# Axial attention block: transposes moved behind the projections and the compression, outputs stored in halves

**Trace summary.** How to read it: one execution, slowest core, us unless ns; L and a number is a source line. 1 busy time by engine, 2 the same in 40 slices (tenths; PEclk the granted TensorE clock), 3 DMA queues, 4 the chain that set the end, 5 groups by cost and what they waited for, 6 DMA issues and landing times.

```text
span 1843.6 us, 52238 instructions
## 1 busy us (share of the span) xinstructions
PE 1787.9 (97%) x18208; PEld 1646.4 (89%) x18208; DVE 1468.5 (80%) x2110; ACT 1222.3 (66%) x2396; POOL 733.5 (40%) x568
## 2 busy tenths in 40 slices
PE   7888999999999999999999999999999999999998
PEld 5777899999999999999999999999999999999887
DVE  5767787888888887878787888888887888788865
ACT  4656676767767676767676767767676767676731
POOL 1241434344434343444434344434343444434343
PEclk9999999999999999999999999999999999999999
DMA  4111111112121212121211111121212121212111
GB/s 133 41 37 32 60 53 58 59 52 65 55 65 51 68 45 75 45 75 45 69 50 59 60 51 65 55 65 54 65 45 75 45 75 45 74 45 67 41 61 50
DMA packets 54272, 107.23 MB, mean 58 GB/s; under 512 B 7632, under 2 KB 27088, under 8 KB 54224
## 3 DMA queue, kind: packets, MB, share of 16 engines
q1 hardware_dynamic: 54080, 106.56, 18.0%
q10 hardware_dynamic: 144, 0.02, 0.0%
HBM read 80.86 MB, written 25.69 MB: 58 GB/s over the span
## 4 chain that ended last, share of the span: by engine, by line
PE 90%; DVE 7%; issue 1%; DMA 1%; POOL 1%; ACT 0%; SPq 0%; DVEq 0%; ACTq 0%; POOLq 0%
PE ps_mlp L368 11%; PE ps_mlp L370 11%; PE ps_mlp L369 11%; PE ps_s L408 11%; PE ps_z L441 8%; PE ps_z L423 6%; PE ps_z L368 6%; PE ps_z L370 6%; PE ps_z L369 6%; PE ps_s L368 6%; PE ps_s L370 4%; PE ps_s L369 4%; DVE z_lo L882 1%; DVE prob L865 1%; DVE score L842 1%
## 5 line engine op out<-in xcount | busy, mean ns | idle before, releaser
L683 ACT ACTIVATE z_hi<-ps_z 128x448 fp32r<-128x448 f32 x448 | 207.4, 549 | 264.1 <-PE ps_z L441 261.4
L1055 POOL TENSOR_TENSOR x_lo<-xs,x_hi 128x448 fp32r<-128x448 f32 x112 | 189.6, 1693 | 398.4 <-DVE x_hi L836 398.4
L647 ACT ACTIVATE u<-ps_s,u_bias 128x448 f32<-128x448 f32 x448 | 273.3, 652 | 26.4 <-PE ps_s L370 26.3
L368 PE MATMUL ps_z<-z_hi,o_lo 128*128 128x224 f32 x896 | 256.1, 286 | 5.7 <-DVE z_lo L882 5.7
L882 DVE TENSOR_TENSOR z_lo<-ps_z,z_hi 128x448 fp32r<-128x448 f32 x448 | 247.6, 615 | 1.0 <-ACT z_hi L683 1.0
L369 PE MATMUL ps_z<-z_lo,o_hi 128*128 128x224 f32 x896 | 247.2, 276 | 0.0
L370 PE MATMUL ps_z<-z_hi,o_hi 128*128 128x224 f32 x896 | 246.5, 275 | 0.0
L842 DVE TENSOR_TENSOR score<-ps_s,rel 120x896 f32<-120x896 f32 x112 | 122.3, 1092 | 124.5 <-PE ps_s L408 124.4
L408 PEld LDWEIGHTS ps_s<-xs,u 128*56 128x56 f32 x7168 | 196.4, 133 | 22.7 <-issue 16.2
L1060 POOL TENSOR_TENSOR xt_lo<-xt,xt_hi 128x512 fp32r<-128x512 f32 x112 | 145.5, 1300 | 172.7 <-ACT xt_hi L659 172.7
L408 PE MATMUL ps_s<-xs,u 128*56 128x56 f32 x7168 | 211.0, 217 | 0.0
(11 more groups left out here) (139 smaller groups left out, 4769.4 us busy)
## 6 DMA issues: line engine op xcount, KB each, us to landing
xs<-xseq SPq DMA_DIRECT2D x112, 224.0 KB, 2.7
xt<-xtok SPq DMA_DIRECT2D x224, 112.0 KB
x_tail<-xtail SPq DMA_DIRECT2D x53, 448.0 KB, 3.4
out<-net SPq DMA_DIRECT2D x53, 448.0 KB, 2.5
xs<-xtail SPq DMA_DIRECT2D x3, 448.0 KB, 3.9
out<-u SPq DMA_DIRECT2D x3, 448.0 KB, 2.7
ay<-wq SPq DMA_DIRECT2D x2, 256.0 KB, 4.1
ay<-wk SPq DMA_DIRECT2D x2, 256.0 KB, 4.6
```

The costliest lines, as they stand in the source:

```text
L368: mm(ps, w_lo, a_hi, start=first, stop=False)
L647: nc.scalar.activation(u[:, :, h, :], ps_un[h % 2][:, 0:BLK].rearrange("p (s i) -> p s i", i=L), ACT.Identity, bias=u_bias[:, br, h:h + 1] ...
L683: nc.scalar.activation(weighed(z_hi, buf, 2 * hs + kk, sq), weighed_ps(kk, sq), ACT.Copy).then_inc(made, 1)
L1055: nc.gpsimd.tensor_tensor(x_lo[:, hs, :], xs[:, hs, :], x_hi[:, hs, :].bitcast(F32), ALU.subtract).then_inc(xlo_made, 1)
```

**Old kernel.**

| | before |
|---|---|
| median of 3 runs | 1847.4 us (1845.01 to 1857.69) |
| profiled execution, time / span | 1845.38 us / 1843.6 us |
| PE busy | 1787.9 us (97%) |
| DVE busy | 1468.5 us (80%) |
| ACT busy | 1222.3 us (66%) |
| POOL busy | 733.5 us (40%) |
| mean granted TensorE clock, share of full speed | 0.993 |
| chain that ended last | PE 90%, DVE 7%, issue 1%, DMA 1%, POOL 1% |

**Computes.**

```python
def _mha(x, qw, qb, kw, kb, vw, vb, pw, pb, rel):
    q = _conv1x1(qw, qb, x).transpose(0, 2, 1, 3).reshape(Bx, Hx, NH, HD, Wx)   # 4 heads of 128, rows of 56
    k = ...                                                                     # the same with kw, kb
    v = ...
    att = jnp.einsum('bhndi,bhndj->bhnij', q, k) * HD ** (-0.5)
    bias = rel[:, idx].reshape(NH, L, L)
    att = jax.nn.softmax(att + bias[None, None], axis=-1)
    out = jnp.einsum('bhnij,bhndj->bhnid', att, v)
    out = out.reshape(Bx, Hx, Wx, NH * HD).transpose(0, 3, 1, 2)
    return _conv1x1(pw, pb, out) + x

ax, ay = jnp.split(x, 2, axis=1)
ax = _mha(ax, ...)
ay = _mha(ay.transpose(0, 1, 3, 2), ...).transpose(0, 1, 3, 2)
net = _conv1x1(cp_w, cp_b, jnp.concatenate([ax, ay], axis=1)) * ls1[None] + x
h = jax.nn.gelu(_conv1x1(m1_w, m1_b, net), approximate=False)
return _conv1x1(m2_w, m2_b, h) * ls2[None] + net
```

**Patch.** On TensorE the transposes of an even half-phase move behind the fourth projection, and those of an odd one behind both projections and the compression, so that both stand directly ahead of the scores. The compression moves between the odd half-phase's two projections and goes through its two output tiles one after the other. ScalarE's copies follow the same order. On VectorE the row products of the softmax's second part move behind the output's second addition, and the addition to the net moves from the next phase to the end of the odd half-phase. The two halves of an output block are stored by two transfers with a semaphore each.

```diff
--- before.py
+++ after.py
@@ -154,7 +154,7 @@
         xt_in = [sem("xt0_in"), sem("xt1_in")]
         tail_in = sem("tail_in")
         late_in = sem("late_in")
-        stored = sem("stored")
+        stored = [sem("stored0"), sem("stored1")]
 
         xhi_made = [sem("xhi0_made"), sem("xhi1_made")]
         xlo_made = sem("xlo_made")
@@ -287,9 +287,10 @@
                 sp.dma_start(dst[:, :, :].rearrange("p t n -> p (t n)"), src).then_inc(sem_in, 16)
 
             def store(c, buf):
-                sp.wait_ge(out_made, 2 * c + 4)
-                dst = out[bass.ds(c, 1)].rearrange("b p n -> p (b n)")
-                sp.dma_start(dst, buf.rearrange("p t n -> p (t n)")).then_inc(stored, 16)
+                for t in range(T):
+                    sp.wait_ge(out_made, 2 * c + 3 + t)
+                    dst = out[bass.ds(c, 1), :, t * BLK:(t + 1) * BLK].rearrange("b p n -> p (b n)")
+                    sp.dma_start(dst, buf[:, t, :]).then_inc(stored[t], 16)
 
             br0, pair0 = attended(0)
             load_weights(br0, (0, 1), qk_in[br0])
@@ -351,9 +352,11 @@
                 if c + 2 < BLOCKS:
                     sp.wait_ge(net_made, 2 * c + 2)
                     load_tail(c + 2, x_tails[c % 2], (tail_in, late_in)[c % 2])
-                sp.wait_ge(stored, 16 * c + 16)
+                for t in range(T):
+                    sp.wait_ge(stored[t], 16 * c + 16)
                 store(c, nets[(c - FIRST + 1) % 2])
-            sp.wait_ge(stored, 16 * (BLOCKS + 1))
+            for t in range(T):
+                sp.wait_ge(stored[t], 16 * (BLOCKS + 1))
 
         @block.tensor
         def _(pe):
@@ -476,13 +479,13 @@
             def compress(c):
                 for t in range(T):
                     pe.wait_ge(out_made, 2 * c + 1 + t)
-                for i in range(T):
-                    pe.wait_ge(cpinhi_made, 2 * c + 3 + i)
-                    pe.wait_ge((cpinlo_x_made, cpinlo_y_made)[i], c + 1)
-                    for t in range(T):
+                for t in range(T):
+                    for i in range(T):
+                        if t == 0:
+                            pe.wait_ge(cpinhi_made, 2 * c + 3 + i)
+                            pe.wait_ge((cpinlo_x_made, cpinlo_y_made)[i], c + 1)
                         last = compress_part(ps_mlp[t], t, i, mo[:, 0:2], mo[:, 2:4])
-                        if i == T - 1:
-                            last.then_inc(cp_done, 1)
+                    last.then_inc(cp_done, 1)
 
             def expand_tile(c, ps, t, hi, lo):
                 for i in range(T):
@@ -539,9 +542,9 @@
                     project(s, 0, prev[0], 2, 1 - buf)
                 if c is not None and known(c):
                     expand(c - 1, (2, 3))
-                probs_t(s + 1)
                 if prev is not None:
                     project(s, 0, prev[0], 3, 1 - buf)
+                probs_t(s + 1)
 
                 s = 2 * q + 1
                 if later is not None:
@@ -558,14 +561,13 @@
                 if c is not None and known(c):
                     contract(c - 1, 1)
                 project(s, 1, cur[0], 0, buf)
+                if c is not None and not (isinstance(c, int) and c == FIRST):
+                    compress(c)
+                project(s, 1, cur[0], 1, buf)
                 if later is not None:
                     probs_t(s + 1)
-                project(s, 1, cur[0], 1, buf)
-                if c is not None:
-                    if isinstance(c, int) and c == FIRST:
-                        late_compress(c)
-                    else:
-                        compress(c)
+                if isinstance(c, int) and c == FIRST:
+                    late_compress(c)
 
             def late_compress(c):
                 if c > FIRST:
@@ -749,9 +751,9 @@
                 if c is not None and known(c):
                     hidden(c - 1, 2, ps_mlp[0])
                     hidden(c - 1, 3, ps_mlp[1])
-                probs_hi(s + 1)
                 if prev is not None:
                     project_out(s, 3, *prev)
+                probs_hi(s + 1)
                 if c is not None and known(c):
                     nc.scalar.activation(warm[:, :], cols[:, 0:1], ACT.Exp)
 
@@ -773,9 +775,9 @@
                         columns_hi(q + 2, 0)
                     rows_hi(q + 1, 1)
                 project_out(s, 0, *cur)
+                project_out(s, 1, *cur)
                 if later is not None:
                     probs_hi(s + 1)
-                project_out(s, 1, *cur)
 
             br0 = attended(0)[0]
             query_weights_out(0, br0)
@@ -827,7 +829,8 @@
             dve.sem_inc(hidhi_made, 3)
             dve.sem_inc(hidlo_a_made, 1)
             dve.sem_inc(out_made, 2)
-            dve.sem_inc(stored, 16)
+            for t in range(T):
+                dve.sem_inc(stored[t], 16)
 
             def columns_hi(q, hs):
                 dve.wait_ge(xs_in[hs], 16 * q + 16)
@@ -852,6 +855,10 @@
                                         ALU.subtract).then_inc(shifted, 1)
 
             def softmax_b(s):
+                row_sums(s)
+                row_products(s)
+
+            def row_sums(s):
                 dve.wait_ge(exped, s + 1)
                 rows_of = expd[:, :, :].rearrange("p h (n j) -> p (h n) j", j=L)
                 nc.vector.tensor_reduce(row_sum[:, :], rows_of, AX_X, ALU.add).then_inc(summed, 1)
@@ -859,6 +866,9 @@
                 if known(s):
                     dve.wait_ge(prob_made, s)
                 nc.vector.reciprocal(row_rec[:, :], row_sum[:, :]).then_inc(inverted, 1)
+
+            def row_products(s):
+                rows_of = expd[:, :, :].rearrange("p h (n j) -> p (h n) j", j=L)
                 dve.wait_ge(inverted, s + 1)
                 if known(s):
                     dve.wait_ge(pt_done, 2 * s)
@@ -904,7 +914,7 @@
             def add_net(c, dst, banks, stores, hi):
                 for t in range(T):
                     dve.wait_ge(cp_done, 2 * c + t + 3)
-                    dve.wait_ge(stored, stores)
+                    dve.wait_ge(stored[t], stores)
                     held = tail_arrived(dve, c)
                     nc.vector.scalar_tensor_tensor(out=dst[:, t, :], in0=banks[t][:, 0:BLK],
                                                    scalar=cp_bias[:, t:t + 1], in1=held[:, t, :],
@@ -946,8 +956,6 @@
 
             def phase(q, cur, later, c=None, buf=0):
                 s = 2 * q
-                if c is not None and known(c):
-                    add_net(c - 1, nets[0], ps_mlp, 16 * c, mo[:, 0:2])
                 softmax_a(s + 1, cur[0])
                 weighed_lo(s, 0, buf)
                 softmax_b(s + 1)
@@ -975,9 +983,13 @@
                     else:
                         split_cpin_y(c, hid, mo[:, 0:2], mo[:, 2:4])
                 if later is not None:
-                    softmax_b(s + 1)
+                    row_sums(s + 1)
                 if c is not None and known(c):
                     add_out(c - 1, 1, nets[0], ps_mlp)
+                if later is not None:
+                    row_products(s + 1)
+                if c is not None and not late:
+                    add_net(c, nets[0], ps_mlp, 16 * c + 16, mo[:, 0:2])
                 if later is not None:
                     probs_lo(s + 1)
 
```

**Predicted.** TensorE, busy 97% of the span, was taken to set the end, so only its losses between groups could be gained. Sum: 1847.4 - 14 - 8, about 1826 us, range 1807 to 1847.

**Outcome.** The edit saved 2.3% of the run time.

| | before | after |
|---|---|---|
| median | 1847.47 us (6 runs, 1845.01 to 1857.69) | 1805.86 us (6 runs, 1802.71 to 1809.43) |
| profiled execution, time / span | 1845.38 / 1843.6 us | 1809.43 / 1806.5 us |
| PE busy | 1787.9 us (97%) | 1770.6 us (98%) |
| DVE busy | 1468.5 us (80%) | 1477.1 us (82%) |
| ACT busy | 1222.3 us (66%) | 1217.2 us (67%) |

The changed kernel takes 0.9768 of the time before (95% interval 0.9745 to 0.9791), 41.6 us less. The profiled spans differ by only 37.1 us, because the profiled execution of the changed kernel (1809.43 us) was the slowest of its six and that of the kernel before (1845.38 us) near its fastest. No matmul was taken out, so these 37.1 us were time between matmuls, or matmuls that followed each other more slowly.

A forecast was written before the change was run, and what follows sets the result against it.

The forecast's parts named there:

- The short wait in the full phases: Odd half-phases: 0.28 us lost between the first projection and the transposes should go, 51 x 0.28 = 14 us.
- The long waits of the first phases: Phases without the tail's filler: transposes wait 23.3 us in 12 waits; at most 16 us to gain, half counted, 8 us.
- The earlier addition to the net lies off the path: VectorE's addition to the net, moved earlier, only lets the compression's banks empty sooner; no gain counted.
- the bad case: ScalarE's projection outputs and VectorE's additions delay low parts; 112 weighings wait 0.4 us each, about 1870 us; slower by over 1%: 0.10.
- The split store lies off the path: Storing an output block in two transfers only lets the compression's banks empty sooner; no gain counted.
- The new danger: From transposes to weighing only the scores cover, 1.01 plus 1.87 us; first pair ready with about half a microsecond left.
- No wait in the even half-phases: TensorE in even half-phases: no wait seen that the change could remove, so no gain counted.

**Why the prediction was too small.**

The change was forecast to gain about 21 us (1826 us, down to 1807); it gained 41.6. The main cause: TensorE no longer waits for VectorE's probabilities ahead of the transposes. In the six first phases, which have no expansion and contraction between their matmuls, this gave 18.8 us of the profiled span, 14.1 of them idle time and 4.7 a higher clock. In the 49 full phases it gave the larger part, 0.27 us, of the 0.41 us that each became shorter (20.3 us in all). The new order in the first phases alone took 1826.0 us, that in the full phases alone 1825.8, and the two ratios to before multiply to the whole. What makes it hold is VectorE's earlier addition to the net: without it the same kernel takes 1870.6 us.

- **The short wait in the full phases, 0.28 us in 51 phases, 14 us.** Right in place and size: the distance from the projection's last matmul to the odd transposes went from 0.37 to 0.11 us in the mean of 49 phases, 13.0 us in all, and the later place of the row products did no harm (the probabilities were done 2.70 us ahead of the transposes). (What made the probabilities late was GpSimd: VectorE's product takes 1.09 us alone and 1.58 us beside GpSimd's subtraction. In a run of the kernel before that started it 0.5 us earlier beside the same subtraction it ended no earlier, and the kernel took 1851.1 us against 1849.5.) But the sum left out what else became shorter in a full phase, 0.15 us or 7.3 us in all: the compression's matmuls follow each other a little faster (twelve take 2.21 us up to the start of the last one instead of 2.26), so do those of the first contraction (2.21 instead of 2.23) and the odd transposes (0.72 instead of 0.75), and the rest, 0.04 us, is spread over the other groups. The reason for these was not tested.
- **The long waits of the first phases, of 16 us only 8 counted, because the wait could come back at the weighing.** This step failed most. At most 16 us was about right for the waiting itself: TensorE's waits for the probabilities fell from 21.9 to 6.4 us. The halving was wrong: nothing came back at the weighing, and 1.4 us came back ahead of projections, so that TensorE's idle time there fell by 14.1 us. And the term had no place for the clock: the same 1689 matmuls of this stretch took 144.2 us at a mean granted clock of 0.93 before and 139.6 us at 0.96 after; with the new order in the first phases alone they took 135.7 us at 0.99, and that stretch became 22.2 us shorter. Before, the clock fell to the lower of its two levels (1.2 and 2.4 GHz) five times there, each time during or right behind a wait for the probabilities of 1.3 to 3.1 us. The Trainium skill ("TensorE: Matmul & The Clock Gate", section "HAM oscillation — how this bites in real kernels") describes a kernel in which a wait between groups of matmuls, there for a DMA, brings the clock back to the lower level each time. The trace agrees in kind, with waits for VectorE; not every wait here was followed by a fall (thirteen waits, five falls).
- **"The earlier addition to the net lies off the path."** Wrong, though the forecast time did not suffer from it. It is off the path only where it now stands. With it put back at the head of the next phase, the queries (the next phase's products on TensorE, which write the bank that the scores came in) waited 61.2 us in 49 times for VectorE to empty that bank, and the kernel took 1870.6 us. With TensorE's order alone, and VectorE as before, it took 1869.1 us for the same reason (55.5 us in 49 waits). The forecast named 1870 us as the bad case, but by another way, the weighing.
- **The split store lies off the path.** Right: with one store the kernel took 1806.8 us.
- **The new danger, low parts of the probabilities too late for the weighing.** Rightly held to be small: in the changed kernel the first pair is ready about 0.6 us before the weighing starts, where half a microsecond was forecast.
- **No wait in the even half-phases.** Right: they take 14.3 us in both.

The end of the kernel, behind the last scores, took 2.2 us longer in the profiled execution of the changed kernel (113.5 us). Three traces with TensorE's old order there showed 111.4 to 113.7 us, five with the new one 112.6 to 116.5, so nothing can be put down to the change.

**What to carry to other kernels.**

When a step on the busiest engine waits for a chain on another, put independent work ahead of it. Do not halve the wait on suspicion: whether it comes back is decided by how long the step's next use is covered, which the trace shows, so count it in full where that cover is long enough. Then go through the other engine's list: a task that used to fill its idle time may now stand between the late step and the next one on the path, and has to move ahead, into the new idle time. An early phase without filler work deserves its own term in the sum, for its waits cost clock as well.

**What the runs showed of the hardware.**

- VectorE's row product, 120 x 896 elements with two inputs in on-chip memory (SBUF), takes 1.09 us alone. Started beside a GpSimd subtraction it takes 1.4 to 2.2 us, and it ended 0.94 or 0.95 us behind GpSimd's end in all 164 such cases of three traces; started 0.5 us earlier it ended no earlier. The GpSimd subtraction that begins beside it in turn takes 1.99 us instead of 1.16. The Trainium skill ("GPSIMD Engine Reference", section "1. Specifications") says that GpSimd shares its SBUF interfaces with VectorE and contends with its instructions of two SBUF inputs; the trace agrees. In this kernel, moving such an instruction earlier was worth nothing while GpSimd's ran.
- The granted clock fell to 0.50 behind waits of TensorE of 1.3 to 3.1 us. Eight transposes then took 1.86 us instead of 1.01.
- The change-over between kinds of matmul is small but differs. From the first transpose to what follows took 0.76 us when a projection followed and 0.92 us when scores did, but that projection then lost 0.08 us between its first two matmuls. The scores started 0.30 us after the last compression matmul, where a projection starts after 0.20. In the mean these differences cancelled: the change-overs of the new order together took as long as those of the old, but for the wait that went.
